# Moving VectorE's expert-row adds from a block after every second turn to every turn, ahead of the path products

**Profiler page.** One profiled execution on the slowest core, in us unless ns is written; L12 is line 12 of the kernel. 1 busy time (PEld: TensorE's weight loads), 2 busy tenths in 40 slices (PEclk: granted clock), 3 DMA queues, 4 the chain that ended last, 5 costly groups with the idle time before them and its releaser, 6 DMA issues.

```text
span 1359.6 us, 21651 instructions
## 1 busy us (share of the span) xinstructions
PE 1120.6 (82%) x6730; PEld 883.0 (65%) x6730; DVE 1096.2 (81%) x2288; ACT 855.6 (63%) x1259; POOL 726.7 (53%) x470
## 2 busy tenths in 40 slices
PE   3979999777999999788668887878788878887776
PEld 1446667666999998455455566666666656666675
DVE  5186774999699999777754457999999989999998
ACT  2579993443444444555536456878788877878785
POOL 0046886001000000766510007999999999999997
PEclk9979996889999999988859998999999999989988
DMA  8003447557655551111210000000000000000002
GB/s 270 4 24 63 88 91 163 163 158 223 144 137 129 119 137 33 41 43 41 62 62 1 0 0 1 1 1 1 2 0 0 0 1 0 0 0 1 0 1 63
DMA packets 176387, 77.20 MB, mean 57 GB/s; under 512 B 111389, under 2 KB 166566, under 8 KB 175910
## 3 DMA queue, kind: packets, MB, share of 16 engines
q1 hardware_dynamic: 171802, 65.39, 19.0%
q0 software_dynamic: 4496, 10.76, 2.7%
HBM read 49.04 MB, written 27.07 MB: 56 GB/s over the span
## 4 chain that ended last, share of the span: by engine, by line
PE 40%; DVE 32%; ACT 11%; issue 9%; DMA 3%; SPq 3%; POOL 2%; DVEq 1%; ACTq 0%; POOLq 0%
DVE RF L1892 9%; DVE RW L811 8%; PE bank L574 7%; ACT bank L691 5%; PE bank L561 3%; DMA RH<-xs_d 2%; PE bank L1303 2%; PE bank L479 2%; PE bank L1130 2%; DVE RP L782 2%; PE bank L506 2%; PE bank L1204 2%; DVE RP L779 2%; ACT L691 2%; PE bank L1320 2%
## 5 line engine op out<-in xcount | busy, mean ns | idle before, releaser
L453 POOL TENSOR_TENSOR RW<-RW 128x1024 f32<-128x1024 f32 x256 | 494.0, 1968 | 156.9 <-ACT RW L652 129.9
L811 DVE SCALAR_TENSOR_TENSOR RW<-RW,RP,bank 128x1024 f32<-128x1024 f32 x256 | 313.5, 1278 | 27.8 <-ACT bank L691 25.7
L691 ACT ACTIVATE bank<-RW 128x1024 f32<-128x1024 f32 x256 | 259.7, 1025 | 45.8 <-DVE RW L811 39.8
L574 PEld LDWEIGHTS bank<-con,RW 128*128 128x128 f32 x2048 | 235.9, 145 | 76.0 <-DVE RW L811 37.8
L574 PE MATMUL bank<-con,RW 128*128 128x128 f32 x2048 | 266.4, 281 | 22.7 <-DVE RW L811 17.5
L1020 POOL DMA_INDIRECT RK<-ys_d,slot x64 | 70.2, 1098 | 234.9 <-DMA ys_d<-RH 210.6
L1892 DVE SCALAR_TENSOR_TENSOR RF<-RV,small,RF 128x512 f32<-128x512 f32 x208 | 156.1, 751 | 6.3
L561 PE MATMUL bank<-RK 128*128 128x128 f32 x512 | 84.3, 332 | 84.7 <-DVE RK L801 84.7
L561 PEld LDWEIGHTS bank<-RK 128*128 128x128 f32 x512 | 77.4, 239 | 108.7 <-issue 81.6
L1501 ACT ACTIVATE RH<-bank,eb 128x256 f32<-128x256 f32 x156 | 63.6, 472 | 38.2 <-PE bank L1194 26.3
L1204 PE MATMUL bank<-RW,RH 128*128 128x128 f32 x624 | 78.7, 280 | 3.2 <-ACT RH L1501 2.5
(11 more groups left out here) (269 smaller groups left out, 2166.1 us busy)
## 6 DMA issues: line engine op xcount, KB each, us to landing
RW<-in_w SPq DMA_DIRECT2D x78, 256.0 KB, 3.1
xs_d<-RS SPq DMA_DIRECT2D x1, 4992.0 KB, 17.1
RH<-xs_d SPq DMA_DIRECT2D x39, 128.0 KB, 3.1
ys_d<-RH SPq DMA_DIRECT2D x39, 128.0 KB, 3.0
klv_d<-RA SPq DMA_DIRECT2D x8, 512.0 KB
RH<-klv_d SPq DMA_DIRECT2D x16, 256.0 KB, 3.5
RA<-in_x SPq DMA_DIRECT2D x4, 512.0 KB, 6.0
klv_d<-RT SPq DMA_DIRECT2D x8, 256.0 KB
```

The source lines that it names most:

```text
L453: pool.tensor_tensor(Z[:, h].rearrange("p (i j) -> p i j", i=NK), sim[:, q % 2, h, 0, :].unsqueeze(2).to_broadcast([P, NK, NK]), sim[:, q ...
L574: mm = pe.matmul(pb[2 + e // 4][:, (e % 4) * P:(e % 4 + 1) * P], Z[:, h, e * P:(e + 1) * P], ident, start=(h == 0 and e % 4 == 0), stop=(h ...
L691: act.activation(SG[:, h % RING, :], Z[:, h, :], ACT.Sigmoid).then_inc(S("sg_done"), 1)
L811: dve.scalar_tensor_tensor(Z[:, h, :], Z[:, h, :], t8[:, q % 2, h, 7:8], SG[:, h % RING, :], ALU.is_ge, ALU.mult).then_inc(S("mk_done"), 1)
```

**Timings so far.**

- time, median of 3 runs: 1363.55 us (1362.08 to 1363.67)
- the profiled execution: time / span: 1361.48 us / 1359.6 us
- busy share of the span: TensorE 82%, VectorE 81%, ScalarE 63%, GpSimd 53%
- granted TensorE clock, mean: 0.927
- mixing stage in the trace: about 545 to 702 us
- granted clock there, by stretch between the blocks of adds: 1.00, 0.86, 0.82, 0.91, 0.56

**Computes.**

```python
o = p_ctx[..., 0:1] * fir_s + p_ctx[..., 1:2] * fir_l + p_ctx[..., 2:3] * delta_out + p_val[..., None] * v
s = _rmsnorm(o, norm_w).reshape(b, l, H * DV) @ W_o
...
for e in range(E):
    h = gelu(xf @ w1[e] + b1[e])
    out = out + combine[:, e:e + 1] * (h @ w2[e] + b2[e])
g = silu(out + shared)
x = x + s * g
```

**Change tried.** The four halves `mix(2b-2)` to `mix(2b+1)`, until now at the end of turns 1, 3, 5 and 7, become two halves in each of the turns 1 to 8, between `rms_norm(b-2)` and `weigh(b-1)`: in turn `b` those of sequence `b-1`. All else stays in its order.

```diff
                 if out_on:
                     rms_norm(b - 2, r)
                 if paths_on:
+                    mix(2 * b - 2)
+                    mix(2 * b - 1)
                     weigh(b - 1)
                 if gate:
                     gate_logits(b)
                 if out_on:
                     dve.wait_ge(S("g_ready"), b // 2)
                     gated_residual(b - 2)
-                if b % 2 == 1 and b < NB:
-                    for n in range(2 * b - 2, 2 * b + 2):
-                        mix(n)
```

**After the run.** The kernel now needs 0.81% less time.

| | median | runs |
|---|---|---|
| before | 1362.82 us | 1361.46 to 1363.67, 4 runs |
| changed | 1351.32 us | 1349.03 to 1354.89, 4 runs |

The ratio is 0.9919, with a 95% interval of 0.9901 to 0.9937: 11.5 us or 0.8% faster. The profiled executions have spans of 1359.6 and 1347.2 us.

A forecast was written before the change was run, and what follows sets the result against it. The prediction took a mixing-stage turn to be bound by a loop across VectorE, ScalarE and TensorE, with the adds inside it every second turn. Its sum: 1363.5 - 14.5 + 4.5 - 1, about 1352.5 us, range 1347 to 1359.

The forecast's parts named there:

- clock and gathers together: Mixing stage: shorter idle times may keep TensorE's clock up, denser gathers may delay GpSimd's sums; together 1 us gained.
- the loss at the end: End of mixing stage: later last adds delay the last weight transfer, so keyed queries start late; 4.5 us lost.
- The gain from the blocks: Mixing-stage turns: taking adds off the chain gives 4.2 us at blocks two to four, some 2 at the first; 14 to 15.
- The fear that TensorE and GpSimd already paced the odd turns: Mixing stage: adds push path products back 1 to 2 us every turn, plus late weights; about 1368 us; slower: chance 0.04.

**Why the prediction was right, and where its sizes were off.**

The forecast was 1352.5 us, in a range of 1347 to 1359, and 1351.32 us was measured. The direction and the mechanism held; that the number came so close is partly luck. In the two profiled executions the gain ahead of the last path products was 22.2 us where the forecast had 15.5 (14.5 for the blocks, 1 for clock and gathers together), and the loss at the end 7.2 us where it had 4.5. That leaves the mixing stage 4.0 us better than forecast. Another 2.6 us were lost in parts of the kernel that the change does not touch, mostly in layer 1, and no term of the forecast stood for them.

**Main cause.** The adds were moved out of the loop that paces a turn into a gap beside it. The turn is a loop: VectorE's gate weights, ScalarE's spreading (1.9 us), TensorE's turning (2.0 us at full clock), VectorE's path products and residual. The kernel before had a block of 16 adds, 4.2 us, inside this loop after every second turn; the changed one has eight adds, 2.2 us, beside the spreading and turning. That they are free there was shown by leaving them out: the turns stayed at 14.63 us and VectorE idled for 2.07 us instead. That the place counts, and not the finer portions, was shown with eight adds in each turn but at its end: 16.5 to 18.2 us a turn, and 120.3 us from the first path products to the last, against 127.4 before and 105.2 changed.

**The gain from the blocks was put at 14 to 15 us; from the first path products to the last, 22.2 were gained.** For the second, third and fourth block the forecast took the 4.2 us that they show on the chain of waits, and some 2 us for the first. The turns that had held the blocks became shorter by 3.3, 5.7, 5.3 and 4.2 us, and two of the turns between them, for which nothing was reckoned, by 1.6 and 2.1 us. The term that was too small is TensorE's clock, which the forecast named, but put at 1 us together with the denser gathers. The second and third block left TensorE idle for 5 us ahead of the path weights, and its granted clock then fell: the same 16 transposes took 3.67 and 3.27 us against 1.96, and the turn behind the second block was full of TensorE work (16.68 of 16.71 us busy). In the changed kernel the idle time there is 0.96 us and the clock 1.00. The Trainium skill ("TensorE: Matmul & The Clock Gate", section "HAM oscillation — how this bites in real kernels") describes this pattern, a loop whose waits throttle TensorE so that each next piece of work starts slow. The trace agrees: a wait put on TensorE cost more than its own length.

With the blocks left in place and TensorE merely kept busy in the gap, the clock stayed at 1.00 up to the last turn and the same stretch took 122.3 us, 5.1 us less than before. Two of its turns lost 1.2 us each, in which a small VectorE instruction took 2.9 us beside two of GpSimd's sums; it took 1.25 us or less in these turns of the kernel before and of the changed kernel. With twice the filling it took 1.25 us too, and these turns took 14.63 us. Without this loss the clock would have given 5.1 + 2.3, about 7.4 us: an estimate from these traces. It leaves 14.8 us for the adds' new place, which is what the forecast had for it.

That attribution is shown for the stage, not for the whole kernel. The kernel with the filling took 1361.67 us, the kernel before 1361.91 beside it; why the kernel did not get faster by it stays open. Parts that no edit touches differ between executions: over the seven profiled kernels the first path products began between 552.5 and 562.7 us, and layer 1 took between 657.7 and 665.2 us. So a gain of a few us in the stage need not be found again in one kernel's time.

**The loss at the end was put at 4.5 us; it was 7.2.** The step was right: the weight loads of layer 1 wait for the last adds, now in turn 8, and hold the keyed queries (the TensorE work that reads these weights), behind which the last sequence's mean square stands. The last transfer was issued 0.9 us after the last path products had begun and took 7.0 us, so the queries began 7.98 us after these products had begun instead of 2.63, which is 5.35 us of the loss. Most of the other 1.9 us is their length, which the forecast left at the old 4.4 us: after the wait of 6.8 us for the transfer they took 7.04 us, at a granted clock of 0.50 instead of 0.83. So the clock is the larger part of what was missing here too. With the last sequence's adds alone put back to the end of turn 7, the stretch behind the last path products fell from 24.5 to 18.4 us and turn 8 grew by 2.1, a net 3.9 us. That kernel took 1345.16 us, 0.9878 of the kernel before (0.9834 to 0.9922), against 0.9919 (0.9901 to 0.9937) for the change. It is probably the better version; the intervals overlap, and the two were not timed side by side.

**GpSimd and the odd turns.** The fear that TensorE and GpSimd already paced the odd turns, so that the adds only push the path products back (1368 us), did not come true. TensorE did fill two of those turns (16.22 of 16.25 us and 16.68 of 16.71), but at a low clock (0.76 and 0.74); at 1.00 it was busy for 12.9 of 14.6 us. GpSimd's gathers fitted: from the second turn on its sums began 0.1 us after the path products had ended. The new chain of waits does run through them:

```profile
605.53 1.26 POOL RW L1041
606.80 1.22 POOL RW L1042
608.10 1.28 POOL RW L1044
609.40 0.02 ACT RW L1590
609.42 0.62 issue
610.05 1.28 ACT L1571
611.34 0.69 ACT RH L1571
612.05 1.19 ACT L1594
613.23 0.11 issue
613.34 0.33 ACT lntmp L1594
...
615.53 1.64 DVE acc L1903 x7
```

Columns: start us, us, what; pieces of 0.06 us and less are left out but for one. From GpSimd's three sums (L1041 to L1044) it goes over ScalarE's square (L1590, 0.62 us of it listed as "issue"), two loads of ScalarE's function tables (1.28 us for L1571, 1.19 on the chain for L1594), gelu and root, to the norm and the adds. The adds stand on this chain, yet taking them out gained no time in a turn: the loop over the path weights ended at almost the same moment. In the turn ahead of these rows TensorE was done with the path weights at 602.93 us and VectorE with the adds at 603.0. A chain lists one of two paths that tie.

**What to carry to other kernels.**

Where an engine idles for another's result inside a loop, that is the place for work that nobody in the loop needs; look also at what the old place did to TensorE, since an idle time of 5 us there cost another 1.7 us in slower path weights and up to 2.1 us in the turn after. Before moving the last piece of such work, follow what its completion releases: here a weight load of 7 us, and an in-order engine that had the critical work queued behind its user. An entry on the chain of waits is worth its length only if no second path ends at the same time.

**What the runs showed of the hardware.**

- Idle times of about 3 us before TensorE's work went either way for its clock: after 2.87 us the clock stayed at 1.00 in one turn (path weights 1.96 us) and fell in the next (3.36 us); after 3.28 us ahead of the mean square it stayed in the changed kernel (1.12 us), after 3.12 us it fell in the kernel without adds (2.07 us).
- The same 32 small matmuls (the keyed queries) took 4.39 us at a granted clock of 0.83, 6.35 at 0.56 and 7.04 at 0.50.
- VectorE's small products with two SBUF inputs slow down beside GpSimd's: 128x48 in 0.21 us where GpSimd does no sum and 1.25 or 2.90 us beside GpSimd's sums, each time ending within 0.1 us of one of them. The Trainium skill ("GPSIMD Engine Reference", section "1. Specifications") has the two share SBUF interfaces when VectorE reads two SBUF inputs; the trace agrees.
- A float32 matmul of 448 columns is two instructions of 0.38 us at a granted clock of 1.00, 0.75 us in all.
